# A graph network on one core: Sqrt and reciprocal for the deviations, row sums from ScalarE's accumulator, and work moved from GpSimd to VectorE and SyncE

### What is the reference?

```python
def _layernorm(x, axis=-1, eps=1e-05):
    m = jnp.mean(x, axis=axis, keepdims=True)
    v = jnp.var(x, axis=axis, keepdims=True)
    return (x - m) / jnp.sqrt(v + eps)

x = _layernorm(x + _L0_gnn_ref(...))   # two mean-aggregating convolutions
x = _layernorm(x + _L1_gnn_ref(...))   # attention, projection, its own layer norm
x = _layernorm(x + _L2_gnn_ref(...))   # MLP on (node, summed edge rows), its own layer norm
x = _layernorm(x + _L3_gnn_ref(...))   # two rounds of message MLP and gated update
```

### What was edited?

In first, second and attend, Ln and Exp become Sqrt on ScalarE and a reciprocal on VectorE. In second and attend the sum of squares is taken by ScalarE's accumulator, with each Square of 128x512 cut into four of 128x128, and VectorE's reduction goes (in first it stays). In attend the two additions go from GpSimd to VectorE, and the 16 small weight loads of a quad on GpSimd become two loads on SyncE. In nodes one subtraction goes from GpSimd to VectorE.

```diff
+    def sum_squares(self, act, h, k, value):
+        for j in range(QUAD):
+            at = k * QUAD + j
+            last = act.activation(self.square[h % self.depth][:, at, :], value[:, j, :], ACT.Square, scale=ROOT,
+                                  accum_out=self.var[(h + 1) % self.depth][:, at:at + 1])
+        last.then_inc(self.squared[k], 1)
...
 sage_first, scalar:
-                    act.activation(s.log[h % 2][:, :], s.var[h % 2][:, :], ACT.Ln, bias=g.eps[:, 0:1]).then_inc(s.log_done, 1)
-                    act.wait_ge(s.log_done, h - 1)
-                    act.activation(s.rstd[h % 2][:, :], s.log[h % 2][:, :], ACT.Exp, scale=-0.5).then_inc(s.rstd_done, 1)
+                    act.activation(s.std[h % 2][:, :], s.var[h % 2][:, :], ACT.Sqrt, bias=g.eps[:, 0:1]).then_inc(s.std_done, 1)
 sage_first, sage_second (std_done: 2 a half-step) and attend (likewise), vector:
                 if 1 < h:
+                    dve.wait_ge(dev.std_done, h - 1)
+                    dve.reciprocal(dev.rstd[h % 2][:, :], dev.std[h % 2][:, :]).then_inc(dev.rstd_done, 1)
                     dve.wait_ge(dev.rstd_done, h - 1)
 sage_second, scalar (attend likewise; its waits are on its own squares):
-                    act.wait_ge(dev.var_done, h - 1)
+                    need(act, dev.rstd_done, h - 3)
+                    if ok(n := h - 4):
+                        act.wait_ge(dev.squared[0], n + 1)
+                    if (k := edge_at(h, 3)) is not None:
+                        act.wait_ge(dev.squared[1], k + 1)
+                    if ok(n := h - 5):
+                        act.wait_ge(dev.squared[2], n + 1)
-                    act.activation(dev.log[h % 2][:, 0:two], dev.var[h % 2][:, 0:two], ACT.Ln, bias=g.eps[:, 0:1]).then_inc(dev.log_done, 1)
-                    act.activation(dev.log[h % 2][:, two:], dev.var[h % 2][:, two:], ACT.Ln, bias=g.eps[:, 1:2]).then_inc(dev.log_done, 1)
-                    act.wait_ge(dev.log_done, 2 * (h - 1))
-                    act.activation(dev.rstd[h % 2][:, :], dev.log[h % 2][:, :], ACT.Exp, scale=-0.5).then_inc(dev.rstd_done, 1)
+                    act.activation(dev.std[h % 2][:, 0:two], dev.var[h % 2][:, 0:two], ACT.Sqrt, bias=g.eps[:, 0:1]).then_inc(dev.std_done, 1)
+                    act.activation(dev.std[h % 2][:, two:], dev.var[h % 2][:, two:], ACT.Sqrt, bias=g.eps[:, 1:2]).then_inc(dev.std_done, 1)
...
-                    act.activation(dev.tiles(h, 1), v[k % 2][:, :, :], ACT.Square, scale=ROOT).then_inc(dev.squared[1], 1)
+                    dev.sum_squares(act, h, 1, v[k % 2][:, :, :])
 sage_second, vector (attend likewise):
-                    dve.tensor_reduce(dev.var[h % 2][:, :], dev.square[(h - 1) % 2][:, :, :], mybir.AxisListType.X, ALU.add
-                                      ).then_inc(dev.var_done, 1)
 attend, sync (of_heads broadcasts the 8 rows over 16 partitions each):
+                    need(sp, msg_done, k - 2)
+                    sp.dma_start(alpha[k % 3][:, :], of_heads(g.alpha, k)).then_inc(alpha_here[k % 3], 16)
+                    need(sp, self_done, k - 2)
+                    sp.dma_start(own_alpha[k % 3][:, :], of_heads(g.own_alpha, k)).then_inc(own_here[k % 3], 16)
 attend, gpsimd:
-                if (k := at(h, -4)) is not None:
-                    load_weights(k)
-                if (k := at(h, 1)) is not None:
-                    landed(pool, rows_here, k)
-                    need(pool, v2_done, k - 2)
-                    pool.tensor_tensor(extra[k % 3][:, :, :], at_dst[k % 2][:, :, :], per_tile(g.row[:, 3, :]), ALU.add).then_inc(extra_done, 1)
-                if (k := at(h, 4)) is not None:
-                    pool.wait_ge(x2_done, k + 1)
-                    need(pool, v3_done, k - 3)
-                    pool.tensor_tensor(extra2[k % 4][:, :, :], x2[k % 2][:, :, :], per_tile(g.row[:, 4, :]), ALU.add).then_inc(extra2_done, 1)
 attend, vector, at the end of the half-step:
+                    landed(dve, rows_here, k)
+                    dve.tensor_tensor(extra[k % 3][:, :, :], at_dst[k % 2][:, :, :], per_tile(g.row[:, 3, :]), ALU.add).then_inc(extra_done, 1)
+                if (k := at(h, 4)) is not None:
+                    dve.wait_ge(x2_done, k + 1)
+                    dve.tensor_tensor(extra2[k % 4][:, :, :], x2[k % 2][:, :, :], per_tile(g.row[:, 4, :]), ALU.add).then_inc(extra2_done, 1)
 last_nodes, from gpsimd to vector (after cand_h):
-                    pool.tensor_tensor(diff[n % 3][:, :], vT[n % 5][:, :], cand[n % 3][:, :], ALU.subtract).then_inc(diff_done, 1)
+                if ok(n := h - 3):
+                    dve.wait_ge(cand_done, n + 1)
+                    need(dve, part_done, n - 2)
+                    dve.tensor_tensor(diff[n % 3][:, :], vT[n % 5][:, :], cand[n % 3][:, :], ALU.subtract).then_inc(diff_done, 1)
```

More of the change, by code:

```diff
@@ L432, in __init__ @@
         self.var = [ph.sb(f"{name}_var{b}", [P, count * QUAD]) for b in range(depth)]
-        self.log = [ph.sb(f"{name}_log{b}", [P, count * QUAD]) for b in range(depth)]
+        self.std = [ph.sb(f"{name}_std{b}", [P, count * QUAD]) for b in range(depth)]
         self.rstd = [ph.sb(f"{name}_rstd{b}", [P, count * QUAD]) for b in range(depth)]
+        self.cleared = ph.sem(f"{name}_cleared")
         self.squared = [ph.sem(f"{name}_squared{k}") for k in range(count)]
-        self.var_done, self.log_done, self.rstd_done = (ph.sem(f"{name}_{n}") for n in ("var_done", "log_done", "rstd_done"))
+        self.var_done, self.std_done, self.rstd_done = (ph.sem(f"{name}_{n}") for n in ("var_done", "std_done", "rstd_done"))
+    def sum_squares(self, act, h, k, value):
[4 more added lines that the diff above has]
+        last.then_inc(self.squared[k], 1)
     def tiles(self, h, k):
@@ L649, in _ @@
                         dve.wait_ge(dev.squared[2], n + 1)
-                    need(dve, dev.log_done, h - 3)
+                    need(dve, dev.std_done, h - 3)
                     dve.tensor_reduce(dev.var[h % 2][:, :], dev.square[(h - 1) % 2][:, :, :], mybir.AxisListType.X, ALU.add
@@ L796, in _ @@
         def _(act):
+            act.wait_ge(dev.cleared, 2)
             for h in range(halves):
@@ L818, in _ @@
                     act.wait_ge(v_done, k + 1)
-                    act.activation(dev.tiles(h, 1), v[k % 2][:, :, :], ACT.Square, scale=ROOT).then_inc(dev.squared[1], 1)
+                    dev.sum_squares(act, h, 1, v[k % 2][:, :, :])
                 if ok(n := h - 3):
                     act.wait_ge(out_done, n + 1)
-                    act.activation(dev.tiles(h, 0), out[n % 2][:, :, 0, :], ACT.Square, scale=ROOT).then_inc(dev.squared[0], 1)
+                    dev.sum_squares(act, h, 0, out[n % 2][:, :, 0, :])
                 if ok(n := h - 4):
                     act.wait_ge(v3_done, n + 1)
-                    act.activation(dev.tiles(h, 2), v3[n % 2][:, :, :], ACT.Square, scale=ROOT).then_inc(dev.squared[2], 1)
+                    dev.sum_squares(act, h, 2, v3[n % 2][:, :, :])
         @block.vector
@@ L829, in _ @@
             for b in range(2):
-                dve.memset(dev.square[b][:, :, :], 1.0)
+                dve.memset(dev.var[b][:, :], 1.0).then_inc(dev.cleared, 1)
             for h in range(halves):
@@ L857, in _ @@
                     need(dve, dev.squared[1], k - 1)
+                    need(dve, rows_done, k - 1)
                     dve.tensor_tensor(v[k % 2][:, :, :], in_tiles(ps_v), pre[k % 3][:, :, :], ALU.add).then_inc(v_done, 1)
@@ L860, in _ @@
                     dve.wait_ge(u_summed, n + 1)
+                    need(dve, v3_done, n - 1)
                     dve.tensor_tensor(out[n % 2][:, :, :, :].rearrange("p j k d -> p j (k d)"), ps_u[:, :, :, :].rearrange("p j k d -> p j (k d)"),
@@ L864, in _ @@
                 if 1 < h:
+                    dve.wait_ge(dev.std_done, 2 * (h - 1))
+                    dve.reciprocal(dev.rstd[h % 2][:, :], dev.std[h % 2][:, :]).then_inc(dev.rstd_done, 1)
                     dve.wait_ge(dev.rstd_done, h - 1)
@@ L867, in _ @@
                     dve.wait_ge(extra_done, n + 1)
+                    need(dve, x3_done, n - 1)
                     for j in range(QUAD):
@@ L1206, in at, with of_heads @@
             return k if not odd and 0 <= k < edges else None
+        def of_heads(table, k):
+            return table[:, slots(k)].unsqueeze(1).broadcast_to([HEADS, HEAD_DIM, GROUP])
         @block.sync
@@ L1226, in _ @@
         def _(pool):
[L1227 to L1236, removed]
-            for h in range(-4, halves):
-                if (k := at(h, -4)) is not None:
-                    load_weights(k)
-                if (k := at(h, 1)) is not None:
-                    landed(pool, rows_here, k)
-                    need(pool, v2_done, k - 2)
-                    pool.tensor_tensor(extra[k % 3][:, :, :], at_dst[k % 2][:, :, :], per_tile(g.row[:, 3, :]), ALU.add).then_inc(extra_done, 1)
-                if (k := at(h, 4)) is not None:
```

(45 more changed lines are left out.)

### Where does the old version spend its time?

One profiled execution on the slowest core, in us unless ns is written; L12 is line 12 of the kernel. 1 busy time (PEld: TensorE's weight loads), 2 busy tenths in 40 slices (PEclk: granted clock), 3 DMA queues, 4 the chain that ended last, 5 costly groups with the idle time before them and its releaser, 6 DMA issues. The chain is left out here.

```text
span 5426.1 us, 63320 instructions
## 1 busy us (share of the span) xinstructions
PE 4390.3 (81%) x17634; PEld 2545.8 (47%) x17634; DVE 3825.6 (71%) x5578; ACT 2973.8 (55%) x4750; POOL 3871.5 (71%) x4105
## 2 busy tenths in 40 slices
PE   7799999677775999716766658886999996999997
PEld 4477777555553444304444434443444443444443
DVE  4588888699997666567777759996555553666665
ACT  3488888799997555407666665553222221222222
POOL 2577777488885777528999945556777775777775
PEclk9899999899998999858888879998999997999998
DMA  8677676466653777624444414443333332333331
GB/s 285 231 218 221 218 221 223 154 170 176 176 174 119 225 230 229 177 73 136 132 129 135 128 60 158 162 159 118 101 104 97 103 100 62 99 87 91 92 92 55
DMA packets 558903, 803.23 MB, mean 148 GB/s; under 512 B 97357, under 2 KB 253632, under 8 KB 558558
## 3 DMA queue, kind: packets, MB, share of 16 engines
q1 hardware_dynamic: 433415, 576.58, 33.7%
q0 software_dynamic: 121760, 219.33, 14.2%
q10 hardware_dynamic: 3383, 3.27, 0.2%
HBM read 513.56 MB, written 298.95 MB: 150 GB/s over the span
## 5 line engine op out<-in xcount | busy, mean ns | idle before, releaser
L127 POOL DMA_INDIRECT round_at_src<-x,of_src_s x392 | 398.1, 1016 | 119.5 <-issue 119.2
L127 POOL DMA_INDIRECT round_at_dst<-x,of_dst_s x392 | 383.7, 979 | 123.9 <-issue 118.5
L1258 PE MATMUL attend_ps_w<-w_W_uv,attend_hid 128*128 128x256 f32 x392 | 173.7, 620 | 226.2 <-ACT attend_hid L1308 226.2
L1689 ACT ACTIVATE round_hid<-round_ps_hid,cols_s 128x512 f32<-128x512 f32 x196 | 134.1, 684 | 312.8 <-PE round_ps_hid L1642 310.5
L135 POOL DMA_INDIRECT h<-first_rows,of_goal_s x196 | 226.2, 1154 | 87.3 <-issue 58.8
L1447 POOL TENSOR_TENSOR nodes_rstd<-nodes_shifted,nodes_minus_half 128x4 f32<-128x4 f32 x98 | 135.2, 1380 | 206.3 <-DVE nodes_shifted L1515 206.3
L135 POOL DMA_INDIRECT out<-round_res,of_goal_s x196 | 235.2, 1200 | 54.5 <-issue 53.3
L1231 POOL DMA_DIRECT2D attend_alpha<-alpha x392 | 192.0, 519 | 114.7 <-POOLq L37 114.7
L127 POOL DMA_INDIRECT second_at_src<-h,of_src_s x196 | 211.3, 1078 | 87.6 <-issue 51.1
L135 POOL DMA_INDIRECT x<-attend_rows,of_goal_s x196 | 205.2, 1047 | 95.4 <-issue 52.2
L1745 DVE TENSOR_TENSOR_SCAN round_total<-round_keep,round_total,round_hid 128x512 f32<-128x512 f32 x192 | 241.8, 1276 | 40.1 <-ACT round_hid L1689 32.7
(11 more groups left out here) (380 smaller groups left out, 14556.0 us busy)
## 6 DMA issues: line engine op xcount, KB each, us to landing
x<-first_x SPq DMA_DIRECT2D x196, 256.0 KB
hidden_xT<-in_xT SPq DMA_DIRECT2D x98, 256.0 KB, 4.3
h<-hidden_h POOLq DMA_DIRECT2D x98, 256.0 KB, 4.7
first_xT<-in_xT SPq DMA_DIRECT2D x98, 256.0 KB, 3.0
second_x<-x SPq DMA_DIRECT2D x98, 256.0 KB, 4.0
x<-second_x SPq DMA_DIRECT2D x98, 256.0 KB
scores_x_in<-x SPq DMA_DIRECT2D x98, 256.0 KB
x<-scores_x SPq DMA_DIRECT2D x98, 256.0 KB, 4.2
```

Source lines behind the costliest of these rows:

```text
L127: pool.indirect_dma_start(out=rows[:, u, :], out_offset=None, in_=table, in_offset=bass.IndirectOffsetOnAxis(ap=index[:, QUAD * n + u:QUAD ...
L1258: last = pe.matmul(psum[:, j, :, :], columns[:, j * P:(j + 1) * P], weights[:, :, :], start=True, stop=True)
L1689: act.activation(hid[k % 2][m][:, :], ps_hid[m][:, :], ACT.Relu, bias=g.col[:, c:c + 1]).then_inc(hid_done, 1)
```

### How long did it take before?

| | before |
|---|---|
| median of 3 runs | 5424.83 us (5415.62 to 5429.21) |
| profiled execution, its own time | 5428.1 us |
| span of its trace | 5426.1 us |
| mean granted TensorE clock | 0.925 |
| busy: PE, VectorE, ScalarE, POOL | 4390.3, 3825.6, 2973.8, 3871.5 us |

### Did it help?

Change in run time: -6.1%.

The changed kernel takes 5092.91 us (5086.99 to 5099.77) against 5423.61 us: ratio 0.9392, interval 0.9375 to 0.9409, 331 us less.

The account below looks back on a forecast made before the run. It took GpSimd to bound attend, first and second, and VectorE to bound nodes. Savings of 150 us in attend, 30 in nodes, 10 in second and 0 in first summed to 190, giving 5235 us, range 5165 to 5315.

Parts of the forecast that it names:

- That attend is bound by GpSimd and would be bound by VectorE after: Attend: GpSimd, 92% busy, sets the pace before; VectorE was expected to set it after, at about 12 us a quad.
- That VectorE would then need about 12 us a quad, 150 us saved: Attend: VectorE was expected to set a pace of about 12 us; 3 us by 49 quads, 150 us saved.
- That taking the loads off GpSimd frees attend: Attend: 16 weight loads at 0.52 us and two additions leave GpSimd, which falls to under 6 us a quad.
- Second, 10 us: Second: ScalarE and VectorE lose work, but GpSimd is full too; only its few waits can go, 10 us.
- Nodes, 30 us: Nodes: the subtraction moves to full VectorE, but a slowed instruction there recovers; net 0.3 us by 98, 30 us saved.
- First, 0: First: bound by GpSimd in the same way as second, so it stays unchanged, 0 us saved.
- The way to the slower side: Second and attend: 128-column Squares with accumulator cost 0.62 us each, ScalarE limits, about 5470 us; slower given 0.04.

### Why was the prediction right in direction and wrong in size?

**The main cause of the 331 us is attend, 260 us of them: its limit went from GpSimd's instruction stream to VectorE, and VectorE then ran at 10.26 us a quad without gaps (99% busy), from 15.20.** It took all three edits of attend together, since VectorE's own limit lay right under GpSimd's: with GpSimd's weight loads alone moved away the kernel took 5419.7 us, and attend 15.14 us a quad. The forecast was 190 us, 150 of them in attend. Measured from the first weighted message of attend to the first instruction of nodes:

| attend's loads | additions | deviations | us a quad | attend, us | kernel, us |
|---|---|---|---|---|---|
| GpSimd | GpSimd | Ln, Exp, reduction (before) | 15.20 | 808 | 5423.6 |
| SyncE | GpSimd | Ln, Exp, reduction | 15.14 | 803 | 5419.7 |
| GpSimd | GpSimd | Sqrt, accumulator | 14.90 | 775 | 5397.0 |
| SyncE | VectorE | Ln, Exp, reduction | 14.22 | 757 | 5370.4 |
| SyncE | VectorE | Sqrt, reduction | 12.70 | 671 | 5211.4 |
| GpSimd | VectorE | Sqrt, accumulator | 12.64 | 666 | 5213.4 |
| SyncE | GpSimd | Sqrt, accumulator | 11.85 | 629 | 5167.9 |
| SyncE | VectorE | Sqrt, accumulator (after) | 10.26 | 548 | 5092.9 |

The first four rows differ in attend alone, with all else as before; the last four differ in attend alone, with all else as changed. Across that line the attend column compares, not the kernel time. Moving the loads alone gained nothing measurable in the kernel, and 117 us of attend as the last of the three steps; the deviations gained 33 us of attend with GpSimd still loaded and 209 us (757 to 548) with it relieved: 86 for Sqrt in place of Ln and Exp, 123 for the accumulator in place of the reduction.

Point by point:

- *That attend is bound by GpSimd and would be bound by VectorE after* was right: 92% and 71% busy before, 45% and 99% after. TensorE's granted clock rose too in these stretches, from 0.81 (a mix of full and half speed) to 1.00, but TensorE was not what attend stood waiting for: from 2420 to 2860 us of the kernel before VectorE waited some 8 us for it.
- *That VectorE would then need about 12 us a quad, 150 us saved* is the step that failed. The prediction's own terms, 11 us of work less 2.4 for the reductions plus 1.8 for additions and reciprocals, made 10.4, and 10.26 was measured; the rest up to 12 had no term, and if it stood for waits, no row carried them. The waits did not come. With attend's sums alone put back on VectorE's reduction the kernel took 5211.4 us, and even then VectorE stood at 97%: without a table load both Sqrts were over while VectorE was still in its scan. In the changed kernel they were over 0.8 us before the scan. The gap of 1.74 us by 49 quads is 85 us of the miss; the phase's lead-in and drain are another 22 us shorter (808 less 48 times 15.20, against 548 less 48 times 10.26), which the sum left out.
- *That taking the loads off GpSimd frees attend* was only half the mechanism. With the loads alone moved, GpSimd was 41% busy and the kernel no faster. The two additions left on GpSimd ran beside VectorE's four scaled additions and stretched them from 1.13 to 3.46 us. The sums close: 15.14 less these 2.33 us is 12.8, what VectorE needs with its waits, and 1.37 us for two additions of its own makes 14.2, the pace with loads and additions moved (14.22). That the pace with the loads alone moved came out so close to the old one is a chance of this kernel's timing.
- *Second, 10 us*, since GpSimd is full there and only its few waits can go: 12 were measured. In the middle of the phase nothing was gained, as said: VectorE and ScalarE got 13 to 18 points of time free, but GpSimd's two groups of indirect DMAs went from 409 to 423 us, and from its first to its last group of rows second took 632.5 us before and 633.7 after. What went lies at the ends, 4 us ahead of the first group and 9 behind the last; that it came near 10 is in part luck. Before and after:

```profile
L874 DVE TENSOR_TENSOR second_rows<-second_v,second_dev_rstd x49: 675/680/693, 1085.3 to 1717.8; 128x512 f32<-128x512 f32 x49
...
L883 DVE TENSOR_TENSOR second_rows<-second_v,second_dev_rstd x49: 677/692/3672, 1057.9 to 1691.6; 128x512 f32<-128x512 f32 x49
```

- *Nodes, 30 us*: 34 were measured. The last multiplication fell from 1.70 to 0.68 us once GpSimd's subtraction was gone, and the subtraction costs 0.68 us on VectorE: 0.33 us by 98 groups is 32 us.
- *First, 0*, since GpSimd sets its pace too, is a second step that failed: 24 were measured. It is no scatter between executions: first took 858.6 to 859.7 us in the four traces that have it as before, and 831.5 to 836.4 in the four that have it changed. 16 us lie between its first and last group of rows, where three groups of indirect DMAs on GpSimd took 616 us in place of 626 and waited 6 us less for rows, and 8 us in the drain behind them. What shortens GpSimd's instructions there is open.
- *The way to the slower side*, a Square of 128 columns as dear as one of 512, did not come: these pieces start 0.29 us apart with the reading of the accumulator, less than the 0.4 us expected and half of 0.62. ScalarE ended at 72% in attend and 77% in second, and never set the pace.

### What carries over to other kernels?

When an engine is full, add up what the next one needs in the same stretch, and let a pace rest on that sum; an allowance for waits has to name the wait. Here VectorE's wait for the deviations went with ScalarE's table loads, even where the round trip between the two engines stayed. Edits that touch two limits lying close together have to be priced together: here the weight loads alone gave nothing measurable and the deviations alone 26 us, the whole of attend 260. Before work is left on a second engine because that engine has time, look at what its instructions do to the one beside it.

### What did the runs show of the hardware?

GpSimd's two-input additions hold up VectorE's instructions of two SBUF inputs beside them, although the trace shows no wait between the two. A VectorE instruction of 128x128 that takes 0.34 us took up to 2.68 us in the kernel with the loads alone moved, about two GpSimd additions of 1.29 us back to back; in nodes one of 0.68 us took 1.70 in the mean. In the profile this is VectorE's busy time, not its idle time. The four scaled additions in all quads with the loads alone moved (count, shortest/median/longest ns):

```profile
L1366 DVE SCALAR_TENSOR_TENSOR attend_v<-attend_out,attend_dev_rstd,attend_extra x196: 337/340/2677, 2425.5 to 3156.6; 128x128 f32<-128x128 f32 x196
```

In each of the 44 quads that show it there, the held instruction ends 0.16 us after GpSimd's addition does. The Trainium skill, page "SBUF — State Buffer", section "SBUF: two separate sides", says that VectorE and GpSimd share a pair of ports under an exclusive lock, and that the one that comes second stands fully blocked where VectorE reads two SBUF operands. The trace agrees on what is held: the stretched instructions read two SBUF tiles, while in second of the kernel before VectorE's additions that read one tile from PSUM kept their 0.68 and 1.21 us beside GpSimd's. Who comes second it does not settle: with the additions put back on GpSimd in the changed kernel the held instruction starts 0.4 us before the first addition by the profile, in which spans on GpSimd are rough.

ScalarE's accumulator comes as an instruction of its own, between the Squares. The changed kernel in attend, in order of time:

```profile
2605.10 0.19 ACT L443 ACTIVATION_READ_ACCUMULATOR attend_dev_square<-attend_v 128x1 f32 x1
2605.20 0.29 ACT L443 ACTIVATE attend_dev_square<-attend_v 128x128 f32<-128x128 f32 x1
...
2605.39 0.19 ACT L443 ACTIVATION_READ_ACCUMULATOR attend_dev_square<-attend_v 128x1 f32 x1
2605.49 0.29 ACT L443 ACTIVATE attend_dev_square<-attend_v 128x128 f32<-128x128 f32 x1
```

Read by their durations, a piece would cost 0.48 us; by their starts it costs 0.29, since the two overlap. Four of them take 1.2 us in place of 0.62 for the whole Square, and spare VectorE half a reduction of 1.21 us, since in attend one reduction sums two Squares.
